# A Mamba-2 layer with a small expert layer behind it: the carried state's products move behind the output projection on TensorE, and VectorE's mask products move ahead of the second half of y

### What is the reference?

```python
proj = layernorm(x) @ in_proj_w.T                 # gate, hs|B|C, dt
hBC  = silu(causal_conv4(hBC) + conv_b)           # hs, B, C
X    = hs * dt ;  A_cs = cumsum(-exp(A_log) * dt)
Y_diag = ((C B^T) * L) X                          # within a chunk, L the decay mask
states = (B * decay)^T X                          # one state per chunk, then carried on
Y_off  = (C carried_state) * exp(A_cs)            # from the chunks before
y = Y_diag + Y_off + D * hs
y = rmsnorm_over_group(y * silu(gate)) * norm_weight
x = x + y @ out_proj_w.T
x = x + lora_moe(layernorm(x))                    # the second layer
```

### Which lines change?

Two edits of order; no instruction is added or taken away. On TensorE `project_state(tb)` moves from ahead of `project_out(tc)` to behind it (and behind `squares(tc)`), in all steps that have a tc, a tb and a ta, that is k = 1 to 61 of each row. On VectorE `tap` 3 and the two mask products move ahead of `y_off`.

```diff
@@ VectorE
                     if conv:
                         tap(ta, 2)
+                    if conv:
+                        tap(ta, 3)
+                    if tx and tx.n >= 2:
+                        mix(tx, 0)
+                        mix(tx, 1)
                     if tb:
 
                         done(dve, "yoff_pe", tb.i)
                         done(dve, "y_sum", tb.i - 1)
                         dve.wait_ge(s[f"sdo_in{tb.q}"], (tb.pair + 1) * 32)
                         v.tensor_tensor(y2[:], bank_b[:, P:T], sdo[:, tb.q, :], ALU.mult).then_inc(s["y_off"], 1)
-                    if conv:
-                        tap(ta, 3)
...
-                    if tx and tx.n >= 2:
-                        mix(tx, 0)
-                        mix(tx, 1)
                     if conv:
                         fall_off(ta, 0)
@@ TensorE
-                    if tb:
+                    if tb and not (tc and ta):
                         project_state(tb)
...
                         project_out(tc)
                         if tc.g == NG - 1:
                             squares(tc)
+                        if tb and ta:
+                            project_state(tb)
```

### Where does the old version spend its time?

The page is one execution under the profiler, slowest core; times in us unless marked ns, Lnnn a source line. Parts: engine busy times, 40 slices in busy tenths (PEclk is TensorE's granted clock), DMA queues, the critical chain, the costliest instruction groups (busy, mean ns, idle before and its releaser), DMA issues.

```text
span 1665.1 us, 29059 instructions
## 1 busy us (share of the span) xinstructions
PE 1625.8 (98%) x9720; PEld 1366.2 (82%) x9720; DVE 1406.4 (84%) x2392; ACT 1089.3 (65%) x2959; POOL 692.4 (42%) x432
## 2 busy tenths in 40 slices
PE   7999999999999999999899999999999999999978
PEld 5888888888888888888688888888888888888865
DVE  5888888888888889889878888898888898888875
ACT  5677666767767666766467667676676667666640
POOL 3344434444444443444335344444444434434430
PEclk9999999999999999999999999999999999999999
DMA  4355445445544444544135445454454445455311
GB/s 141 121 146 146 120 138 143 131 128 143 139 124 139 141 128 134 145 119 117 38 98 164 133 141 137 125 141 140 124 138 141 129 132 145 119 138 146 90 56 51
DMA packets 101556, 210.92 MB, mean 127 GB/s; under 512 B 13600, under 2 KB 30624, under 8 KB 101280
## 3 DMA queue, kind: packets, MB, share of 16 engines
q1 hardware_dynamic: 101408, 209.06, 43.8%
HBM read 205.87 MB, written 3.15 MB: 126 GB/s over the span
## 4 chain that ended last, share of the span: by engine, by line
PE 91%; DVE 5%; issue 2%; DMA 1%; ACT 1%; POOL 1%; SPq 0%; DVEq 0%; POOLq 0%; ACTq 0%
PE bank_a L930 21%; PE bank_c L930 20%; PE bank_d L1049 7%; PE acc L1073 7%; PE acc L1075 7%; PE acc L1074 7%; PE bank_b L1058 5%; PE bank_c L939 4%; PE bank_b L1038 3%; PE acc L930 3%; PE bank_c L1038 2%; PE bank_b L930 1%; DVE fall L754 1%; PE bank_d L1083 1%; DVE u L702 1%
## 5 line engine op out<-in xcount | busy, mean ns | idle before, releaser
L362 POOL TENSOR_TENSOR wlo<-wraw,whi 128x1024 fp32r<-128x1024 f32 x128 | 304.5, 2379 | 770.3 <-PE bank_a L930 745.9
L754 DVE TENSOR_TENSOR_SCAN fall<-fade_row,ident 128x512 f32<-128x512 f32 x256 | 313.3, 1225 | 1.0 <-POOL m_t L337 1.0
L702 DVE SCALAR_TENSOR_TENSOR u<-bank_a,par,u 128x511 f32<-128x511 f32 (+2 forms) x384 | 284.9, 742 | 5.6 <-ACT u L501 5.3
L744 DVE SCALAR_TENSOR_TENSOR state<-state,chunk_decay,bank_b 128x64 f32<-128x64 f32 x512 | 121.2, 278 | 173.9 <-PE bank_b L1038 169.1
L510 ACT ACTIVATE x_dt<-bank_c,dt_tok 128x64 f32<-128x64 f32 x992 | 220.5, 377 | 0.0
L510 ACT ACTIVATE x_dec<-bank_c,decay 128x64 f32<-128x64 f32 x744 | 165.6, 322 | 74.1 <-PE bank_c L939 74.1
L930 PE MATMUL bank_a<-xhi,whi 128*128 128x512 f32 x544 | 213.4, 392 | 0.4 <-DVE u L702 0.4
L1073 PE MATMUL acc<-wo_split,y_split 128*128 128x512 f32 x512 | 212.8, 416 | 0.9 <-DVE y_split L825 0.9
L930 PE MATMUL bank_a<-xhi,wlo 128*128 128x512 f32 x544 | 211.8, 389 | 0.0
L930 PE MATMUL bank_a<-xlo,whi 128*128 128x512 f32 x544 | 211.7, 389 | 0.0
L930 PE MATMUL bank_c<-xhi,whi 128*128 128x512 f32 x512 | 202.0, 395 | 0.0
(11 more groups left out here) (246 smaller groups left out, 3258.6 us busy)
## 6 DMA issues: line engine op xcount, KB each, us to landing
wraw<-in_wmain_dram SPq DMA_DIRECT2D x128, 512.0 KB, 4.4
fade_row<-fade_scratch SPq DMA_DIRECT2D x256, 256.0 KB, 4.4
woraw<-in_wo_dram SPq DMA_DIRECT2D x128, 256.0 KB, 3.3
sdo<-exp_acs_scratch SPq DMA_DIRECT2D x256, 96.0 KB, 4.2
wraw<-in_wbc_dram SPq DMA_DIRECT2D x16, 512.0 KB, 3.6
out_dram<-xacc SPq DMA_DIRECT2D x8, 256.0 KB, 2.0
xacc<-in_x_dram SPq DMA_DIRECT2D x4, 256.0 KB, 3.5
xacc<-in_x_dram SPq DMA_DIRECT2D x1, 1024.0 KB, 7.3
```

Source lines behind the costliest of these rows:

```text
L362: v.tensor_tensor(wlo[:, tp.q].rearrange("p a k c -> p (a k c)"), wraw[:, tp.q, :], whi[:, tp.q].rearrange("p a k c -> p (a k c)").bitcast ...
L702: v.scalar_tensor_tensor(out=u[:, lag:T], in0=bank_a[:, 0:T - lag], scalar=hp[:, TAP3 - lag:TAP3 - lag + 1], in1=u[:, lag:T], op0=ALU.mult ...
L754: v.tensor_tensor_scan(fall[:, i], fade_row[:, ta.q, i], ident4[:], 0.0, ALU.mult, ALU.add)\
```

### What were the times without the change?

| what | us |
|---|---|
| median of 3 runs | 1665.23 (1664.77 to 1665.39) |
| profiled execution, its own time | 1666.86 |
| its span, first to last instruction | 1665.1 |
| TensorE (PE) busy | 1625.8, 98% |
| VectorE (DVE) busy | 1406.4, 84% |
| ScalarE (ACT) busy | 1089.3, 65% |
| GpSimd (POOL) busy | 692.4, 42% |

### Did it help?

Slower: a run takes 0.6% more time than it did.

The changed kernel takes 1675.38 us (median of 4 runs, 1673.83 to 1677.17); the kernel before took 1665.0 us (median of 4, 1664.61 to 1665.39) beside it. The ratio is 1.006, with a 95% interval of 1.0048 to 1.0073: the change costs about 10 us. The prediction's median was 1672.4. The profiled execution took 1673.83 us, with a span of 1672.1 us at a granted clock of 0.991.

The account below looks back on a forecast made before the run. TensorE, busy 98% of the span, was taken as the bound. The terms +3.8 - 1.3 - 0.3 + 1.1 + 3.9 = +7.2 us gave a median of 1672.4 us; 8-in-10 range 1665.5 to 1679.

Parts of the forecast that it names:

- the likeliest case: Whole kernel: median from 1668.6 to 1676 us, chance 0.48.
- steps with `squares`: TensorE, 14 steps: state products join an existing full-precision block, about -0.09 us each, -1.3 us (bounds -2 and 0).
- tile 24: Group's end with layer norm, each row: `sg` late in step 25, 2 x 0.55 = +1.1 us (bounds 0 and 3).
- the row ends: Later `carry` of tile 62: +2.1 us in the first row, +1.8 in the second, +3.9 (bounds 0 and +6.6).
- Ordinary steps: TensorE, 108 steps: transposes -0.08, gate +0.115, net +0.035 us a step, +3.8 us (bounds -8.6 to +15).
- rival 2: Faster: gate's first product costs 0.23 us, not 0.31; 122 x -0.08 = -9.8, in all -5, 1660.2; chance 0.06.
- VectorE in ordinary steps: Masks wait for GpSimd, `y_off` at 6.35, `sg` at 9.5, 1.0 us idle left at `carry`; both covers hold, 0 us.
- `sg` at 11.5, 0.55 behind TensorE's need: Step 25: `yg` ends at 9.7 and `sg` at 11.5, so TensorE waits 0.55 us in each row.
- VectorE leaves step 60 about 0.95 later, leaves step 61 about 2 later: Row's end: L382 meets `y_lo`, then holds up the second scan, making `carry` of tile 62 late.
- No change: First rival: format changes cost as said, row ends and tile 24 don't move; +2.2 us, 1667.4; chance 0.26.
- `sg` as the bound of every step: Third rival: the 0.9 us cover is eaten; 0.2 beyond it costs 24 us, 1697; chance 0.08.

Follow-up runs that it names:

- Experiments 4: Changed kernel with the three state products set one by one between the four quarters of `project_out`; 1670.34 us, ratio 1.0023 to the kernel before.
- experiment 5: Changed kernel with the three state products in one block ahead of the last quarter of `project_out`; 1671.84 us, ratio 1.0038 to the kernel before.
- Experiment 6: Changed kernel with the two mask products back behind `yg`, `tap` 3 left ahead of `y_off`; 1697.58 us, ratio 1.019 to the kernel before.
- Experiment 7: Changed kernel with GpSimd's two roots exchanged in step 24, `rms` ahead of `rstd`; 1672.78 us, ratio 1.0045 to the kernel before.
- experiments 2: Kernel before with VectorE's new order alone, TensorE's order as before; 1669.02 us, ratio 1.0017 to the kernel before.
- experiment 9: Changed kernel with the two normalise instructions of step 61 put behind `carry` of step 62; 1672.44 us, ratio 1.0038 to the kernel before.
- experiment 3: Changed kernel with the old order on both engines in steps 24, 25, 60 and 61 of each row; 1669.4 us, ratio 1.0018 to the kernel before.

### Why was the prediction right, and where it was not?

The median was forecast at 1672.4 and came at 1675.38, 3 us higher and near the upper end of the likeliest case (1668.6 to 1676). The terms were further off than that: steps with `squares` 1.3 us and tile 24 1.7 us too low, the row ends 0.9 too high, and there the clock happened to add 1.0. That the sum is as close as it is, is partly luck.

**Ordinary steps: right in every size, not in the reason.** Transposes 0.41 (0.42 predicted), gate 2.86 (2.83 to 2.86), a step of 11.21 (about 11.2), together +3.36 us in 102 steps (+3.5 for 108). But the text priced each change from full precision to fp32r as a fixed sum of its own, and rival 2 turned on the first product alone. Experiments 4 and 5 show that the first fp32r product always costs the extra 0.09, that 0.08 of it comes back, and that what is left is mostly spread over the products behind it, so that it matters where the block stands. How many products of the same kind follow is part of it, but not all, as gate behind `squares` in experiments 4 and 5 shows. What slows those next products stays open.

**VectorE in ordinary steps: right.** The masks lock with GpSimd, `y_off` at 6.21 (6.35), `sg` at 9.26 (9.5), 1.05 us of idle time left (1.0), no wait. Experiment 6 shows what the cover is worth: with 0.24 us of it left, the kernel loses 22 us more.

**Steps with `squares`: wrong, 0 instead of -1.3.** Of the two terms the transposes did give 0.08. The text left out that the block behind `squares` loses what it gives elsewhere: the state products take 0.67 there, instead of the 0.59 they took in front of `project_out`. Changed, on TensorE:

```profile
457.54 0.91 PE L1058 MATMUL bank_b<-c_res,state 128*128 128x128 f32 x6
458.21 0.48 PE L930 MATMUL bank_c<-xhi,whi 128*128 128x512 f32 x1
```

**Tile 24: the place right, the size too small (+2.8, not +1.1).** The failing step is "`sg` at 11.5, 0.55 behind TensorE's need", taken as the only cost. The wait for `sg` came as said: with the roots exchanged, 0.45 us a row is left, for 0.55 forecast. The step in front was missed: GpSimd's two roots in a row, `join` behind them and TensorE's `project_out` behind `join`. Experiment 7 shows that link by itself at 0.9 us a row.

**Row ends: the place right, the delay half of what was forecast, the rest the clock.** The failing step is "VectorE leaves step 60 about 0.95 later, leaves step 61 about 2 later". From the start of step 60 to `carry` of step 61 it is 0.70 us more than before, and to `carry` of tile 62 only 1.06 more (796.53 - 769.05 = 27.48, before 794.68 - 768.26 = 26.42). GpSimd's L382 does hold up the second scan, but it held up `y_lo` before: the two together take 3.04 us of VectorE (0.73 and 2.31) where they took 2.93 (1.72 and 1.21), and the same happens once more in step 61. So `project_state` of step 62 starts 1.0 us later in the first row and 1.0 in the second, where +2.1 and +1.8 were forecast, and it does so in every execution with VectorE's new order, experiments 2, 4, 5 and 7 included. `sg` of step 61 was forecast as late but without a price; it is late by the same 1.0, and experiment 9 shows that it would cost that by itself.

What is left of +0.43 and +2.60, that is -0.6 and +1.6, lies behind `project_state`, and it is the pace of the products there. From the clock's windows of the changed kernel (length, each engine's busy time, then the granted clock), the stretch behind the late start in the first row, and the one behind `carry` in each row:

```profile
790.50:797.50 7.00, 3.58 (x26) 2.72 (x26) 6.93 (x9) 4.64 (x18) 5.27 (x3) 0.59 0.06 5
797.50:802.00 4.50, 4.45 (x16) 3.96 (x17) 4.24 (x8) 1.42 (x3) 0.00 (x0) 0.50 0.30 111
...
1597.50:1601.00 3.50, 3.50 (x11) 2.79 (x10) 2.83 (x5) 0.56 (x1) 0.00 (x0) 0.53 0.00 0
```

0.50 of full is the 1.2 GHz level of the two, 1.2 and 2.4 GHz. TensorE had waited 1.7 us and then 3.4 us ahead of those products in the first row; in the second, 1.7 and 2.4. In the first row the low level begins earlier than before and ends after five products of `project_out`, not eight, so that `project_out` of step 62 takes 3.92 us instead of 4.49; the second row, at full clock before, now has seven products at 0.42 to 0.57 us (`project_out` 4.31 instead of 2.84). These amounts differ between executions of the same order. With the old order at the row's end, step 62 took 14.06 and 8.48 us before, and 12.99 and 9.94 in experiment 3. With the order of the changed kernel it took 13.46 and 10.03, and in experiment 7 14.17 and 8.45. The forecast left a change of this pace out of its middle value; no run here shows what decides it. What the order costs is the 1.0 us a row.

**The rivals.** No change: excluded by the interval, as tile 24 and the row ends did move, and experiment 3, at +0.18%, shows what would be left without them. Faster: excluded, gate stood at 2.86. `sg` as the bound of every step: it did not come, though experiment 6 came to its price by another way, `carry`.

### What carries over to other kernels?

Before an instruction is moved later on an engine that is not the bound, list the few steps in which that engine has least room, here a group's end with the layer norm and the row's end; eight steps of 128 made 5.8 of the 9.45 us, 1.0 of it by the clock. Follow each late result through every queue, also that of an engine that looks idle (two small roots on GpSimd were worth 0.9 us a row). And look first at the largest wait that stands in the profile: moving two instructions from in front of `carry` to behind it gained more than the whole reordering lost in its 102 ordinary steps.

### What did the runs show of the hardware that was not expected?

- Behind a full-precision block, TensorE's first fp32r product takes 0.31 us instead of 0.23, and in most places the following ones take 0.23 to 0.24 instead of 0.227 (12 products: 2.86 against 2.72). Directly behind `squares` in experiments 4 and 5 they take 0.227 from the second on. Three products behind a block and then another projection cost 0.78 + 12 x 0.227. A state product alone between quarters of `project_out` takes 0.14; even so the shortest ordinary steps are still those of the kernel before (mean 11.18, experiments 4 and 5 11.19, changed 11.21).
- That first product starts 0.08 us earlier than the passes ahead of it would let one expect, which gives most of its price back. Where the state products stand behind `squares`, the same 0.08 is lost again at their first pass, 0.19 instead of 0.11: they take 0.67 there and 0.58 elsewhere.
- VectorE's scan, with two SBUF inputs, takes 2.31 us beside GpSimd's L382 and 3.41 beside its L362, where it takes 1.22 alone.
- VectorE's `normalise` pair takes 1.00 us alone and 3.79 beside GpSimd's L389 and L346. The Trainium skill, SBUF — State Buffer, section "Who interferes with whom", lists `tensor_scalar` among the operations that, in some of their modes, take the port pair shared with GpSimd for a whole instruction. The trace agrees that one of the engines waits, and shows that here it is VectorE.
- Two roots of 128x4 elements on GpSimd took 1.93 and 1.79 us, longer than its L382 or L389 over 128x512 (1.32).
